# A routed expert layer's second product: fp32 matmuls replaced by three products of float16 parts

## The edit

The second expert product h @ w2 is done as three float16 products in fp32 PSUM: both h and w2 are scaled by a power of two and split into a high and a low part, and high times high, high times low and low times high are added up. For h, VectorE makes the parts in each block, between the gelu and the product (`h_parts`); the result is scaled back in the operation that adds the bias. The scales come from the data: in cross steps 9 to 111, 32 pieces of 512 KB of w1 and w2 are read by GpSimd's queue and their largest absolute values found by VectorE, one piece per step at most. In steps 126 to 199, w2 is read again in 16 such pieces, four ahead, split by VectorE, and its parts stored to DRAM, from where the expert stage's w2 load takes them. The first half of w1, whose place in the on-chip buffer the pieces use, is loaded when all parts have been stored. Buffers, semaphores and constants that go with it are left out here.

```diff
@@ -93,6 +93,29 @@
+W_PIECE = 1024
+W_TOP = 13
+LEAST_TOP = 2.0 ** -60
+N_TOPS = 2 * E + 2 * E + E
+SEEN = [("w1", e, kd) for e in range(E) for kd in range(KD)] + [("w2", e, half) for e in range(E) for half in range(2)]
+PARTED = [(e, half) for e in range(E) for half in range(2)]
+AT_ONCE = 4
+def chores():
+    todo = {}
+    early = [k for k in range(9, 112) if k % MT not in (0, 1, 2, 3)]
+    for n in range(len(SEEN)):
+        todo[early[n * (len(early) - 1) // len(SEEN)]] = "seen", n
+    todo[early[-1]] = "bias", 0
+    late = [k for k in range(126, 200) if k % MT not in (0, 1, 2, 3)]
+    for n in range(len(PARTED)):
+        todo[late[n * len(late) // len(PARTED)]] = "parted", n
+    assert len(todo) == len(SEEN) + 1 + len(PARTED)
+    return todo, 114, 116
 def work_order():
@@ -111,6 +134,9 @@
         steps[MT * (u + 1) + 3].append(("ct", u, 0))
+    todo, turned, spread = chores()
+    steps[turned].append(("wt", 0, 0))
+    steps[spread].append(("wb", 0, 0))
     for q, (first, last) in enumerate(((141, 161), (164, 187), (188, 204))):
...
@@ -262,7 +291,13 @@
         gq, gk, gq_t = arena[0:DH, 0:T], arena[0:DH, T:T + M], arena[0:DH, 4096:4096 + P]
-        w2e = arena[:, :].rearrange("p (e n) -> p e n", e=E)
+        w2h = arena[:, :].bitcast(F16)
+        w2e = w2h.rearrange("p (e n) -> p e n", e=E)
+        tops, tops_d, tops_e, top_t = (arena[:, P0 + c:P0 + c + n] for c, n in ((8704, N_TOPS), (8744, N_TOPS), (8784, 2 * E), (8800, 1)))
+        w_seek = [duo[:, 2048 + 1024 * b:3072 + 1024 * b] for b in range(2)]
+        w_in = [w1e[:, 1024 * b:1024 * b + 1024] for b in range(AT_ONCE)]
+        w_out = [w1e[:, 4096 + 1024 * b:5120 + 1024 * b].bitcast(F16).rearrange("p (j n) -> p j n", j=2) for b in range(AT_ONCE)]
+        h_hl = [pbuf[:, 1 - b, :].bitcast(F16).rearrange("p (j f n) -> p j f n", j=2, f=NF) for b in range(2)]
         w1v = w1e[:, :].rearrange("p (k n) -> p k n", k=KD)
...
@@ -443,7 +481,8 @@
             sp.dma_start(res_keep.rearrange("(t p) n -> p t n", p=P), res[:, :, :]).then_inc(res_kept, 16)
-            sp.wait_ge(*made(("sv", NQ - 1, S_PAIRS - 1)))
+            for b in range(AT_ONCE):
+                sp.wait_ge(w_kept[b], 16 * len(PARTED) // AT_ONCE)
             w1(0)
@@ -472,8 +511,7 @@
             def w2(e):
-                sp.dma_start(w2e[:, e, :].rearrange("p (f n) -> p f n", f=NF),
-                             a["w2"][e].rearrange("(f p) n -> p f n", f=NF)).then_inc(ld_w2e, 16)
+                sp.dma_start(w2e[:, e, :], w2_parts[e].rearrange("p j n -> p (j n)")).then_inc(ld_w2e, 16)
@@ -542,8 +580,35 @@
+            def piece(of, e, part):
+                if of == "w1":
+                    return a["w1"][e, part * P:part * P + P, :]
+                return a["w2"][e].rearrange("(h f p) n -> h p f n", h=2, p=P)[part]
+            def w_tile(of, tile):
+                return tile if of == "w1" else tile.rearrange("p (f n) -> p f n", n=D)
+            pool.wait_ge(kw_stored, 16)
+            for n, (of, e, part) in enumerate(SEEN):
+                if n >= 2:
+                    pool.wait_ge(w_seen, n - 1)
+                pool.dma_start(w_tile(of, w_seek[n % 2]), piece(of, e, part)).then_inc(w_sk[n % 2], 16)
+            def part_in(n):
+                pool.dma_start(w_tile("w2", w_in[n % AT_ONCE]), piece("w2", *PARTED[n])).then_inc(w_ld[n % AT_ONCE], 16)
+            pool.wait_ge(*made(("ss", NQ - 1, NT - 1)))
+            for n in range(AT_ONCE):
+                part_in(n)
             pool.wait_ge(xn2_ok, NQ)
             pool.tensor_tensor(res[:, :, :], res[:, :, :], b2_b.unsqueeze(1).to_broadcast([P, NT, D]), ALU.add).then_inc(b2_added, 1)
+            for n, (e, half) in enumerate(PARTED):
+                pool.wait_ge(w_parts, n + 1)
+                pool.dma_start(w2_parts[e][:, :, half * W_PIECE:half * W_PIECE + W_PIECE], w_out[n % AT_ONCE]).then_inc(w_kept[n % AT_ONCE], 16)
+                if n + AT_ONCE < len(PARTED):
+                    part_in(n + AT_ONCE)
@@ -749,6 +814,12 @@
                     mm = ffn(item, b)
+                elif kind == "wt":
+                    pe.wait_ge(w_seen, len(SEEN) + 1)
+                    mm = pe.transpose(psum[0:N_TOPS, b, 0:P], tops[:, :], ident[:, :])
+                elif kind == "wb":
+                    pe.wait_ge(w_spread, 1)
+                    mm = pe.matmul(bank(b, N_TOPS), ones[0:N_TOPS, :], tops_d[0:N_TOPS, :], start=True, stop=True)
                 elif kind == "ct":
@@ -1004,11 +1075,13 @@
                 e = expert(b)
-                pe.wait_ge(g_act, b + 1)
+                pe.wait_ge(g_hp, b + 1)
                 if not (isinstance(b, int) and b < 2):
                     pe.wait_ge(g_sum, b - 1)
                 for f in range(NF):
-                    mm = pe.matmul(bank(down_bank[j], D), hT[j][:, f, :], arena[:, ds(e * (NF * D) + f * D, D)], start=(f == 0), stop=(f == NF - 1))
+                    for n, (hp, wp) in enumerate(((0, 0), (0, 1), (1, 0))):
+                        mm = pe.matmul(bank(down_bank[j], D), h_hl[j][:, hp, f, :], w2h[:, ds(e * (2 * NF * D) + wp * NF * D + f * D, D)],
+                                       start=(f == 0 and n == 0), stop=(f == NF - 1 and n == 2))
                 mm.then_inc(g_y, 1)
@@ -1261,7 +1334,7 @@
                 if not (isinstance(b, int) and b < 2):
-                    act.wait_ge(g_y, b - 1)
+                    act.wait_ge(g_hp, b - 1)
                 act.wait_ge(g_b1, b + 1)
@@ -1474,11 +1547,54 @@
                         chunk_norm(s, xn3_ok)
+                elif kind == "wt":
+                    dve.wait_ge(*made(item))
+                    dve.tensor_reduce(top_t[0:N_TOPS, :], psum[0:N_TOPS, side_bank(item), 0:P], AX.X, ALU.max).then_inc(side_read[spot[item][0]], 1)
+                    dve.wait_ge(*read(item))
+                    dve.tensor_scalar(tops_d[0:N_TOPS, :], ident[0:N_TOPS, 0:N_TOPS], top_t[0:N_TOPS, 0:1], None, ALU.mult).then_inc(w_spread, 1)
+                elif kind == "wb":
+                    dve.wait_ge(*made(item))
+                    expert_scales(item)
                 elif kind == "ct":
                     dve.wait_ge(*made(item))
                     if s == 0:
                         dve.wait_ge(kw_stored, 16)
                     normalise(s, item)
+            def chore(kind, n):
+                if kind == "bias":
+                    dve.wait_ge(ld_small, 48)
+                    dve.tensor_reduce(tops[:, 4 * E:5 * E], b1x[:, :, 0:NF], AX.X, ALU.max, apply_absolute_value=True).then_inc(w_seen, 1)
+                elif kind == "seen":
+                    of, e, part = SEEN[n]
+                    col = (0 if of == "w1" else 2 * E) + 2 * e + part
+                    dve.wait_ge(w_sk[n % 2], 16 * (n // 2 + 1))
+                    dve.tensor_reduce(tops[:, col:col + 1], w_seek[n % 2], AX.X, ALU.max, apply_absolute_value=True).then_inc(w_seen, 1)
+                else:
+                    e, b = PARTED[n][0], n % AT_ONCE
+                    hi, lo = (w_out[b][:, j] for j in range(2))
+                    scale = w_scale[:, E + e:E + e + 1]
+                    dve.wait_ge(w_ld[b], 16 * (n // AT_ONCE + 1))
+                    dve.wait_ge(w_scaled, 1)
+                    if n >= AT_ONCE:
+                        dve.wait_ge(w_kept[b], 16 * (n // AT_ONCE))
+                    dve.tensor_scalar(hi, w_in[b], scale, None, ALU.mult).then_inc(w_hi, 1)
+                    dve.wait_ge(w_hi, n + 1)
+                    dve.scalar_tensor_tensor(out=lo, in0=w_in[b], scalar=scale, in1=hi, op0=ALU.mult, op1=ALU.subtract).then_inc(w_parts, 1)
+            def expert_scales(item):
+                tops_all = psum[:, side_bank(item), 0:N_TOPS]
+                ch.link(dve.tensor_reduce(tops_e[:, :], tops_all[:, 0:4 * E].rearrange("p (e n) -> p e n", n=2), AX.X, ALU.max))
+                dve.scalar_tensor_tensor(out=tops_e[:, 0:E], in0=tops_e[:, 0:E], scalar=float(D), in1=tops_all[:, 4 * E:5 * E],
+                                         op0=ALU.mult, op1=ALU.add).then_inc(side_read[spot[item][0]], 1)
+                dve.wait_ge(*read(item))
+                ch.link(dve.tensor_scalar(tops_e[:, :], tops_e[:, :], LEAST_TOP, None, ALU.max))
+                ch.link(dve.tensor_scalar(tops_e[:, :].bitcast(I32), tops_e[:, :].bitcast(I32), EXPONENT, None, ALU.bitwise_and))
+                dve.tensor_scalar(w_scale[:, :].bitcast(I32), tops_e[:, :].bitcast(I32), -1.0, float((254 + W_TOP) << 23), ALU.mult, ALU.add).then_inc(w_scaled, 1)
+                ch.link(dve.tensor_scalar(tops_e[:, :], tops_e[:, :], 2.0 ** -W_TOP, None, ALU.mult))
+                dve.tensor_tensor(w_back[:, :], tops_e[:, 0:E], tops_e[:, E:2 * E], ALU.mult).then_inc(w_scaled, 1)
+                dve.wait_ge(w_scaled, 2)
+                dve.tensor_copy(b1x[:, :, NF], w_scale[:, 0:E]).then_inc(w_scaled, 1)
@@ -1514,6 +1630,8 @@
                     side(item)
+                if k in todo:
+                    chore(*todo[k])
```

(38 more changed lines are left out.)

## The program it belongs to

```python
# cross attention: q (2048, 16 heads of 16), k and v (1601 rows)
scores = jnp.einsum('bnhd,bmhd->bhnm', q, k) * scale
attn = jax.nn.softmax(scores, axis=-1)
out = jnp.einsum('bhnm,bmhd->bnhd', attn, v).reshape(B, N, IMAGE_DIM)
...
# experts: x (2048, 256), W1 (8, 256, 1024), W2 (8, 1024, 256), float32
logits = x @ Wr + br
idx = jnp.argmax(logits, axis=-1)
gates = softmax(logits)[idx]
for ei in range(8):
    h = jax.nn.gelu(xf @ W1[ei] + b1[ei], approximate=False)
    y = h @ W2[ei] + b2[ei]
    out = out + y * (gf * (idxf == ei))[:, None]
```

## Baseline

| | |
|---|---|
| time, median of 3 runs | 874.45 us (872.63 to 874.57) |
| the profiled execution's own time | 874.16 us |
| its span | 872.3 us |
| mean granted TensorE clock | 0.967 |

### Its profile

One profiled execution on the slowest core, in us unless ns is written; L12 is line 12 of the kernel. 1 busy time (PEld: TensorE's weight loads), 2 busy tenths in 40 slices (PEclk: granted clock), 3 DMA queues, 4 the chain that ended last, 5 costly groups with the idle time before them and its releaser, 6 DMA issues. The chain is left out here.

```text
span 872.3 us, 13189 instructions
## 1 busy us (share of the span) xinstructions
PE 806.7 (92%) x4840; PEld 380.8 (44%) x4841; DVE 308.6 (35%) x786; ACT 562.7 (65%) x817; POOL 116.8 (13%) x93
## 2 busy tenths in 40 slices
PE   4999998899999999999999999999988379999995
PEld 2545643222222222222222232232337379999995
DVE  6935785421221433021262003012133733333332
ACT  1888322689888988888889889878751123333332
POOL 0234820000000000000012000000000113333332
PEclk9999999899999999999999999999998579999998
DMA  9000125640000000300001900000019921111110
GB/s 269 8 0 1 66 48 94 192 97 1 1 1 1 1 2 24 75 1 1 1 1 45 336 6 1 2 1 1 1 62 359 362 87 54 45 54 51 52 49 22
DMA packets 34520, 53.96 MB, mean 62 GB/s; under 512 B 3228, under 2 KB 26912, under 8 KB 34336
## 3 DMA queue, kind: packets, MB, share of 16 engines
q1 hardware_dynamic: 29632, 40.15, 16.5%
q0 software_dynamic: 3696, 12.46, 4.3%
q10 hardware_dynamic: 1136, 0.60, 0.3%
HBM read 37.33 MB, written 16.52 MB: 62 GB/s over the span
## 5 line engine op out<-in xcount | busy, mean ns | idle before, releaser
L1193 ACT ACTIVATE arena<-psum 128x1024 f32<-128x1024 f32 (+1 forms) x416 | 391.7, 1042 | 45.3 <-PE psum L812 45.2
L826 PE MATMUL psum<-arena,vbuf 128*17 128x512 f32 (+1 forms) x1664 | 219.5, 600 | 2.7 <-ACT arena L1193 1.5
L812 PE MATMUL psum<-w1e,arena 64*128 64x512 f16 (+1 forms) x832 | 130.9, 384 | 5.3 <-DMA w1e<-q_parts 2.0
L1267 ACT ACTIVATE pbuf<-psum,duo 128x128 f32<-128x128 f32 x176 | 47.8, 383 | 103.5 <-PE psum L1001 103.5
L812 PEld LDWEIGHTS psum<-w1e,arena 64*128 64x128 f16 (+1 forms) x832 | 29.5, 96 | 148.6 <-ACT arena L1193 95.7
L670 PE MATMUL psum<-w1e 128*128 128x512 f16 (+1 forms) x384 | 90.9, 380 | 2.3 <-DVE duo L1416 1.3
L1001 PEld LDWEIGHTS psum<-vbuf,duo 128*128 128x128 f32 x704 | 84.2, 196 | 1.0
L1001 PE MATMUL psum<-vbuf,duo 128*128 128x128 f32 x704 | 84.4, 280 | 0.0
L1011 PE MATMUL psum<-arena,pbuf 128*128 x336 | 76.0, 379 | 0.0
L1011 PEld LDWEIGHTS psum<-arena,pbuf 128*128 128x128 f32 x336 | 62.3, 190 | 7.5
L670 PEld LDWEIGHTS psum<-w1e 128*128 128x128 f16 (+1 forms) x384 | 34.7, 98 | 67.8 <-issue 25.8
(11 more groups left out here) (236 smaller groups left out, 721.6 us busy)
## 6 DMA issues: line engine op xcount, KB each, us to landing
w1e<-in_w SPq DMA_DIRECT2D x2, 4096.0 KB, 20.2
arena<-in_w SPq DMA_DIRECT2D x8, 1024.0 KB, 14.6
w1e<-q_parts SPq DMA_DIRECT2D x32, 128.0 KB, 4.6
arena<-k_parts SPq DMA_DIRECT2D x32, 100.1 KB, 7.7
res<-in_x SPq DMA_DIRECT2D x4, 512.0 KB, 12.6
q_parts<-duo SPq DMA_DIRECT2D x8, 256.0 KB, 2.3
q_whole<-duo SPq DMA_DIRECT2D x4, 512.0 KB, 6.2
res_keep<-res SPq DMA_DIRECT2D x1, 2048.0 KB, 13.4
```

Source lines behind the costliest of these rows:

```text
L812: mm = pe.matmul(bank(2 * (i % 3) + e, QC, n), kst[half, HP * g + hf, t * P:t * P + n], qst[c % 2][half, HP * g + hf, :], start=True, stop ...
L826: mm = pe.matmul(psum[32 * h:32 * h + VW, O_CROSS, :], vx[0:n, t, hh * VW:(hh + 1) * VW], p_x[(2 * k + h // 2) % 6][0:n, (h % 2) * QC:(h % ...
L1193: act.activation(p_x[i % 6][0:n, :], psum[0:n, 2 * (i % 3):2 * (i % 3) + 2, :].rearrange("p b n -> p (b n)"), ACT.Exp, scale=SCORE).then_i ...
L1267: ins = act.activation(hT[j][:, f, :], psum[:, 2 * j + f // 4, (f % 4) * P:(f % 4) * P + P], ACT.Gelu, bias=b1b[j][:, f:f + 1])
```

## Timing with the edit

Change in run time: -0.39%.

The changed kernel takes 870.81 us (median of 8 runs, 868.93 to 871.96) against 874.18 us before (8 runs, 872.63 to 874.85). The ratio is 0.9961, with a 95% interval of 0.9952 to 0.9970: 3.4 us less, 0.4% and clear of the interval, where 15 us had been forecast. The profiled execution took 870.87 us, its span is 869.0 us, the mean granted clock 0.960.

The account below looks back on a forecast made before the run. TensorE was taken as the limit in the expert blocks and busy 109.21 of 110 us in the cross steps; 874.4 - 17 + 1 + 2 - 1.5 = about 859 us, range 852 to 867 us.

Parts of the forecast that it names:

- the term for the preparation: Cross steps: searches and splits run in VectorE's idle time, costing only where banks are read late or pieces land late: +2 us.
- The count of VectorE's free time: Cross steps: VectorE busy only 24.11 of 110 us, so some 70 us of searches and splits fit into idle time.
- The gain of the product: Expert blocks: second product 0.85 us shorter, a round falls to about 6.3 us, some 20 rounds give back 17 us.
- The cost of a float16 product: Second expert product: 24 float16 passes at about 0.107 us each make 2.56 us.
- no wait for weight loads: Second expert product: weight loads should hide beneath the float16 passes.
- VectorE's parts: Expert blocks: two VectorE operations, about 0.69 and 1.23 us, over before the block's second product is due.
- the later scatters and gathers: Expert blocks: scatter and gather move back by over 1 us, using up slack but not all of it.
- the w2 load with longer rows: Load of w2 from parts with longer rows may end 1 to 2 us sooner; counted as -1.5 us.
- the first parts: Expert blocks: the first block waits for its parts, +1 us.
- The strongest rival named beforehand: Late pieces hold VectorE and TensorE 0.5 us or more at 49 pieces, blocks stay above 6.9 us: about 880; slower 0.05.

## Review

### Why the prediction was wrong

**The main cause.** The kernel came out at 870.8 us instead of 859, and about 9 of these 12 us come from one collision. Splitting w2 begins at cross step 126, and VectorE's first subtraction, both of whose tensors lie in SBUF, started 0.6 us after GpSimd had begun to add b2 to all of res, one instruction of 9.4 us with its tensors in SBUF too. The subtraction took 9.84 us instead of 1.28. Behind it on VectorE stood the copy that frees the PSUM bank of the cross values, so TensorE stood still for 8.56 us, and its clock was then at 1.2 GHz until about 471.5 us, so that eight value products took 1.91 us instead of 1.05. With nothing changed but the splits beginning eight steps later, the kernel took 861.2 us, 0.9858 of the kernel before instead of 0.9961: about 9 us for one number in a schedule.

**The step that failed** was the term for the preparation: it was to run in VectorE's idle time and to cost 2 us, for banks read late and pieces landing late. In the traces before and after the change the cross steps took 10.1 us more. With the preparation kept and the expert product left in fp32, the kernel took 11.4 us more than before. The count of VectorE's free time was right: of 110 us of cross steps it had been busy 24, and with the splits moved all 49 pieces cost nothing that can be measured (the last copy of the cross output started at 640.7 us against 641.75 before, and a kernel with the float16 product and no preparation at all took 861.1 us, the same). What was left out is the other engine: the addition on GpSimd was in the profile before, 8.99 us long, at 455.22 us, in the very steps at which the diff puts the first splits. The prediction asked how much time VectorE had, not with whom it would run.

**How the two engines hold each other** is shown by the same addition cut into 16 instructions: the subtraction beside them took 1.64 us, VectorE's scaling 1.22 us instead of 0.75, and single pieces up to 1.70 us, where a piece takes 0.73 us with nothing beside it. Each waits for the end of an instruction of the other. (The whole addition took 14.12 us instead of 9; by an estimate from the 0.69 us between pieces that are not held, about 2 us of that come from the cutting itself.) A mere share of bandwidth would have left the subtraction as long as before. The copy from PSUM took 0.69 us beside the uncut addition, as anywhere else. The Trainium skill says this in "SBUF — State Buffer", section "Who interferes with whom": VectorE and GpSimd share a pair of SBUF ports by an exclusive lock, which in VectorE's two-port modes whoever issues first holds for the whole instruction; a VectorE instruction with two SBUF inputs contends with a GpSimd instruction that reads SBUF, and one with at most one SBUF input, outside the two-port modes, does not. The traces agree: 9.84 us for the two-input subtraction, and 0.69 us for the copy from PSUM. The scaling, which took part in the waiting, ran at 1024 columns in 0.75 us where the subtraction took 1.28; that it is a two-port mode that makes it so fast is inferred from this. The hold could be seen before the change: an operation of VectorE on 16 columns, with two tensors in SBUF, took 0.35 us beside the addition and 0.17 us elsewhere.

**The gain of the product was of the right kind and too large.** The estimate of 0.85 us a round made 17 us of 20 rounds; the rounds went from 7.245 to 6.56 us, 13.6 us. The cost of a float16 product was nearly met (0.109 us against an estimate of 0.107, no wait for weight loads). What was missed are gaps of up to 0.8 us ahead of the second product in some rounds. With the addresses of w2 fixed, so that TensorE reads no expert number and computes none of the 16 addresses of a block there, 20 rounds took 128.9 us, where four kernels with computed addresses took 131.3 to 133.8, and no such gap was left ahead of the second product. So what belongs to the computed addresses, hidden behind a round of 7.2 us, is not always hidden behind one of 6.4. Whether the read of the number, the 16 computations or the supply of the instructions for them, some 20 in each block, takes the time was not separated.

**Right:** VectorE's parts (0.75 and 1.28 us) fit into the shorter round (a wait for them shows once, 0.2 us); the later scatters and gathers held up nothing while the blocks were running; the w2 load with longer rows and the first gathers gave back 3.0 us in the traces where 1.5 less 1 us for the first parts had been allowed.

**A term left out** is the end of the kernel. The prediction set the later scatters against slack, and behind the last block there is none: from the last transposes to the end took 13.2 us before and 14.6 after. The last scatter is issued 5.9 us behind these transposes before and 6.7 us after, as VectorE makes another block's parts ahead of the last result; what lengthened the stretch behind the scatter's issue from 7.4 to 7.9 us is open.

**What may or may not be a cost of the change:** in the pair of traces the routing takes 3.3 us longer after it, and the forecast had nothing for it. Its code is the same. In the shorter traces (51.5 us) TensorE was at 1.2 GHz for 3.4 us shortly after the last cross step and for 6.8 us at the next fall, in the longer ones (54.5 to 54.8 us) for 6.8 and 10.2 us; its waits ahead of the first fall, 0.7, 0.9 and 1.4 us, were alike. Both traces with the fp32 product are short, and of five with the float16 product four are long. The short one of these is the fastest of four runs of its kernel (856.2 us, the others 858.0 to 859.4), so both kinds seem to occur with one program. But all runs of the kernel before lie within 2.3 us (872.55 to 874.85), less than the 3.3 us at stake. So whether the float16 product makes the longer kind more frequent stays open. The preparation is hardly the reason: the trace with the product and no preparation has 54.5 us, the one with the preparation and the fp32 product 51.5.

The strongest rival named beforehand, late pieces that hold VectorE at each of the 49 and end at 880 us, had the right victim, VectorE's fixed order, and the wrong culprit: VectorE waited 17.3 us for pieces to be searched, six times, and TensorE hardly noticed.

### What to carry to other kernels

Before work is put into the idle time of VectorE, lay its operations beside GpSimd's in the timeline: two tensors in SBUF on one and a long instruction on the other can cost the length of that instruction, and hold all that stands behind in VectorE's order (here 8.56 us of TensorE's time, once). Long GpSimd instructions are the ones to keep clear of; moving the new work by a few steps was better (861.2 us) than cutting the long instruction (864.1 us, of which 2.1 us show in the cross steps). When an inner round gets shorter by removing matrix work, look for what had been hidden behind it, here what belongs to computed addresses; and look at the end of the kernel, where nothing hides a later last step (1.4 us here).

### What the runs showed of the hardware that was not expected

- A VectorE subtraction of 1024 columns in SBUF took 9.84 us beside one GpSimd addition of 9.36 us, 1.64 us beside the same addition in 16 instructions, and 1.28 us alone; a scaling of one SBUF tensor took 1.22 us beside the pieces and 0.75 us alone. GpSimd's pieces took 1.17 or 1.70 us beside these and 0.73 us alone.
- TensorE's second product in fp32 with 8 computed addresses left no gap in rounds of 7.245 us; in float16 with 16 computed addresses and rounds of 6.41 us there were gaps of up to 0.8 us (3.6 us of waits in 20 rounds), and no wait of this kind with fixed addresses.
- The same code of the routing took 51.5 us in three traces and 54.5 to 54.8 us in four; the first two stretches at 1.2 GHz were 3.4 and 6.8 us long in the former, 6.8 and 10.2 us in the latter.
